# The order of four loads on ScalarE's queue at the start of a fused attention and feed-forward kernel

### What is the reference?

```
q, k, v = x @ Wq.T + bq, x @ Wk.T + bk, x @ Wv.T + bv      # each transposed to (b, 128, 256)
k = causal_conv(k, ssm_k_kernel) + ssm_k_D * k             # by FFT
kv = k * v per pair of channels in a head                  # 8 x 8 products
y = causal_conv(kv, ssm_kernel) + D * kv                   # 16 filters of 256 lags
y = sum(q * y) ; x = layernorm(x + y @ Wo.T + bo)
x = layernorm(x + ffn(x))                                  # 128 -> 512 -> 512 -> 512 -> 128
```

### Which lines change?

The issue of `bqkv` moves from the first to the fourth place on ScalarE's queue. `lags`, `dcol` and `kd` each move one place up. Sizes, destinations and semaphores stay.

```diff
         @block.scalar
         def _(act):
-            act.dma_start(bqkv[:], a["bqkv"].partition_broadcast(P)).then_inc(loaded["bqkv"], 16)
             act.dma_start(lags[:, P - 1:], a["lags"]).then_inc(loaded["lags"], 16)
             act.dma_start(dcol[:], a["dd"]).then_inc(loaded["lags"], 16)
             act.dma_start(kd[P - 32:, :], a["kd"]).then_inc(loaded["kd"], 16)
+            act.dma_start(bqkv[:], a["bqkv"].partition_broadcast(P)).then_inc(loaded["bqkv"], 16)
```

### What does the profiler show before the change?

The page is one execution under the profiler, slowest core; times in us unless marked ns, Lnnn a source line. Parts: engine busy times, 40 slices in busy tenths (PEclk is TensorE's granted clock), DMA queues, the critical chain, the costliest instruction groups (busy, mean ns, idle before and its releaser), DMA issues.

```text
span 173.5 us, 2536 instructions
## 1 busy us (share of the span) xinstructions
PE 164.4 (95%) x790; PEld 132.7 (76%) x790; DVE 124.9 (72%) x258; ACT 99.4 (57%) x163; POOL 79.8 (46%) x88
## 2 busy tenths in 40 slices
PE   6999998999999999999999999999999999999950
PEld 2777575757988875888888888888888888899950
DVE  1349999999999997992537989681499974342641
ACT  2360699011125319646479975768999987773310
POOL 2007699999998994980201442203018610000231
PEclk9999999999999999999999999999999999999997
DMA  4979995011000000000000000000000100000021
GB/s 122 332 250 420 321 258 145 0 20 44 0 0 4 0 0 0 2 0 4 2 0 0 0 4 0 34 26 0 0 4 2 62 0 4 0 0 0 3 95 34
DMA packets 8127, 9.51 MB, mean 55 GB/s; under 512 B 880, under 2 KB 6064, under 8 KB 8112
## 3 DMA queue, kind: packets, MB, share of 16 engines
q1 hardware_dynamic: 7824, 9.06, 16.5%
q10 hardware_dynamic: 288, 0.25, 0.5%
HBM read 8.23 MB, written 1.07 MB: 54 GB/s over the span
## 4 chain that ended last, share of the span: by engine, by line
PE 70%; POOL 13%; DVE 5%; issue 5%; DMA 3%; ACT 2%; POOLq 1%; DVEq 0%; ACTq 0%
PE psum L854 44%; PE psum L814 9%; PE psum L813 6%; POOL kv0a L431 5%; POOL xs_b L419 4%; POOL xs_a L419 3%; DMA wx<-in_first 3%; PE psum L890 2%; PE psum L830 2%; DVE prod_a L610 1%; DVE xs_a L610 1%; DVE tok L595 1%; PE psum L779 1%; PE psum L799 1%; PE psum L777 1%
## 5 line engine op out<-in xcount | busy, mean ns | idle before, releaser
L854 PE MATMUL psum<-hidden,wr 128*128 128x512 f32 (+1 forms) x312 | 67.7, 372 | 0.0
L854 PEld LDWEIGHTS psum<-hidden,wr 128*128 128x128 f32 x312 | 54.2, 189 | 9.7
L669 DVE TENSOR_TENSOR hidden<-ring,hidden 128x512 fp32r<-128x512 f32 x36 | 27.0, 763 | 23.4 <-ACT hidden L556 23.4
L536 ACT ACTIVATE ring<-psum,scales 128x512 f32<-128x512 f32 x44 | 29.8, 687 | 18.8 <-PE psum L854 18.4
L556 ACT ACTIVATE hidden<-ring 128x512 fp32r<-128x512 f32 x44 | 26.7, 629 | 2.7 <-DVE ring L663 2.2
L431 POOL TENSOR_TENSOR kv<-tok,k 128x512 f32<-128x512 f32 x16 | 16.7, 1069 | 19.2 <-PE psum L814 16.8
L629 DVE TENSOR_REDUCE y<-qy 128x64 f32<-128x512 f32 x32 | 20.7, 670 | 0.1
L620 DVE TENSOR_TENSOR qy<-psum,tok 128x512 f32<-128x512 f32 x32 | 20.7, 674 | 0.0
L437 POOL TENSOR_TENSOR hidden<-ring,hidden 128x512 fp32r<-128x512 f32 x8 | 11.9, 1489 | 18.7 <-ACT hidden L556 18.7
L397 POOL TENSOR_SCALAR rstd<-mv 128x4 f32<-128x4 f32 (+1 forms) x9 | 2.5, 276 | 36.3 <-DVE mv L702 29.9
L814 PE MATMUL psum<-kv,toep 128*128 128x256 f32 x64 | 19.0, 379 | 0.0
(11 more groups left out here) (92 smaller groups left out, 237.5 us busy)
## 6 DMA issues: line engine op xcount, KB each, us to landing
w<-in_w SPq DMA_DIRECT2D x4, 704.0 KB, 9.6
toep<-lags_out SPq DMA_DIRECT2D x8, 256.0 KB, 5.5
tok<-in_x SPq DMA_DIRECT2D x4, 256.0 KB, 3.3
wx<-in_xT SPq DMA_DIRECT2D x3, 256.0 KB, 6.1
out_x<-tok SPq DMA_DIRECT2D x3, 256.0 KB, 2.2
spec<-in_spec SPq DMA_DIRECT2D x1, 385.0 KB, 5.0
wx<-in_first SPq DMA_DIRECT2D x1, 320.0 KB, 4.4
out_x<-tok SPq DMA_DIRECT2D x2, 128.0 KB, 2.8
```

The source lines that it names most:

```text
L536: nc.scalar.activation(ring_of(b), src, func, scale=scale).then_inc(act_ready, 1)
L669: v.tensor_tensor(t[:, 1, b[2], :], ring_of(b), t[:, 0, b[2], :].bitcast(F32), ALU.subtract)\
L854: ins = nc.tensor.matmul(out, wt, xt, start=(i == 0), stop=(i == len(todo) - 1))
```

### What were the times without the change?

| | before |
|---|---|
| time, median of 3 runs | 174.65 us (174.60 to 174.68) |
| the profiled execution: its time, its span | 175.32 us, 173.5 us |
| PE busy (share of the span) | 164.4 us (95%) |
| DVE busy | 124.9 us (72%) |
| ACT busy | 99.4 us (57%) |
| POOL busy | 79.8 us (46%) |
| mean granted TensorE clock | 0.993 of full speed |

### Faster or slower?

Slower: a run takes 1.8% more time than it did.

The changed kernel takes 178.36 us (median of 6 runs, 176.83 to 179.60), the kernel before 174.62 us in the same comparison. The ratio is 1.0185, with a 95% interval of 1.0155 to 1.0214: slower, and whether by 2% is open. The ratio leaves out the changed kernel's two longest runs (179.53 and 179.60 us), which lie over 1.5% above its fastest, so it stands for 3.2 us where the medians are 3.7 us apart. The four runs that it rests on spread from 176.83 to 178.74 us, the six of the kernel before from 174.22 to 174.75. The profiled execution took 178.74 us with a span of 176.9 us, 3.4 us over the kernel before in both.

What follows compares the result with a forecast made beforehand. Loads in the first ten microseconds were taken to set the order: bias landing 7.6 + additions 1.12 + 0.29, with gaps about 9.1 us against 8.69, delays the end 0.4 us. Forecast 175.05 us, range 174.5 to 175.7.

Steps and rivals of the forecast that it cites:

- no earlier than that, by about 7.6 us in the likeliest case: ScalarE's queue, fourth place: the 192 KB bias, issued at 2.11 us, lands no earlier than kd's 7.7 us, likeliest about 7.6 us.
- the sum: VectorE before the spectrum: landing 7.6 + bias additions 1.12 + kd addition 0.29, with small gaps about 9.1 us, against 8.69.
- VectorE's 0.4 us: End of VectorE's kd addition: about 9.1 us against 8.69, making the spectrum, its coefficients and VectorE's products 0.4 us later.
- what lies behind the spectrum is passed on in full: From spectrum to kernel end: coefficients and VectorE's products follow on the chain without slack, so all 0.4 us reaches the end.
- nothing is gained by lags and D: The earlier lags and D loads gain nothing, as their store waits for ScalarE's order.
- The other side: First loads: bias lands at 6.6 us, costing nothing; first load lands up to 0.4 us earlier; kernel takes 174.3 us.

### Why was the prediction wrong?

The forecast was 175.05 us, 0.4 us slower, with a range up to 175.7 us; the kernel took 178.36 us. The direction came out right, and the path from the bias over VectorE and the spectrum to the end was right; the size was too small by a factor of eight to nine.

**Main cause.** The bias broadcast lands too late, because it is issued at 2.1 us, after SyncE's queue has issued its spectrum load of 385 KB and as it issues another part of x, and moves in their company. In the profile of the changed kernel it landed at 10.0 us and not at 5.2, and VectorE, TensorE and the filter's spectrum waited for it; VectorE's first product started at 15.98 and not at 12.05 us. Two runs show it. With SyncE's queue held after its second load, the same load from the same place landed in 3.3 us and not in 7.9 (the time of that kernel, 176.49 us, was set by the later parts of x, which were held too). With the bias in second place, issued at 1.16 us ahead of the spectrum load, the kernel took 174.66 us and the loss was gone. Its place in its own queue is not the main cause: first in its queue but issued at 2.17 us it still landed at 8.8 us (the kernel took 176.91 us, but there all of ScalarE's work was held with it, so only the landing counts). Nor is the broadcast: read as 128 rows from the fourth place, the kernel took 177.75 us. How the cost divides into the loads ahead of the bias and those beside it is open. The later parts of x came late in the same company, but did not set the time: ScalarE was done with copying them at 11.80 us, and the spectrum that it copies next was ready only at 14.36 us.

**The step that failed: "no earlier than that, by about 7.6 us in the likeliest case".** The landing of kd, 16 KB from the fourth place at 7.7 us, was taken as that of 192 KB from there, "with the same bytes ahead of and in it" (and the 7.6 us lie even before the 7.7 that were to be the earliest). The order of the bytes was not the same. In the kernel before, ScalarE's queue had moved 0.21 MB by 5.2 us, the bias and lags, mostly beside the first load, and only kd's 16 KB were left. In the changed kernel it had moved 0.03 MB by 5.1 us, nothing of the bias; when kd, now third, landed at 6.8 us it had moved 0.13 MB, about half of the bias; the whole 0.23 MB were through at 9.6 us, against the spectrum, idft and three parts of x on SyncE's queue. The landing was 10.0 us, 2.4 us beyond the term of the sum; in three other profiles with the bias fourth and SyncE's queue not held it was 8.4 to 9.0 us. Here the small load's row showed about when its queue was reached, and not when a large load in its place was through.

**A slack that the sum put at nothing.** It passed VectorE's 0.4 us on to the spectrum in full. In the kernel before the addition of kd ended at 8.69 us, but TensorE's matmuls on the spectrum began at 9.08 us, behind its own projections. In the changed kernel the addition ended 2.68 us later (11.37 us) and the matmuls began 2.34 us later (11.42 us): 0.34 us were slack. With the predicted end of the addition at 9.1 us the spectrum would have been less than 0.1 us late by this estimate, so a landing at 7.6 us would hardly have shown: that the forecast came out on the slower side owes something to luck.

**The step that was missing: the clock.** The sum put nothing for a change in TensorE's own work on the spectrum, 1.36 us in the kernel before. In the profile of the changed kernel TensorE first idled for 4.1 us, its granted clock was 0.50 from 11.3 to 14.6 us, and the six pairs of matmuls took 2.94 us and not 1.36: 1.58 us of the 3.9. It does not happen in every profile: after an idle time of 1.8 us, with the bias read as 128 rows, five of the six pairs took 0.22 to 0.24 us and the granted clock stayed at 1.00. Of the six runs of the changed kernel, four had a mean granted clock of 0.980 to 0.987 and took 177.98 to 179.60 us, two 0.996 and 0.997 and took 177.77 and 176.83 us. The pages of the Trainium skill tell of such a fall to 1.2 GHz after an idle stretch (TensorE: Matmul & The Clock Gate, section Part 1: The HAM clock gate), and the trace agrees with its 0.50 after 4.1 us of idle time. A run with filler matmuls kept the pairs at 0.22 us but let them start 1.5 us after VectorE's addition (177.95 us), so the clock's share of the median is only argued.

**Right: what lies behind the spectrum is passed on in full.** The prediction said that a delay of the spectrum reaches the end without slack. The first product started 3.93 us late, and the last step on GpSimd's queue 3.94 us late; a store that took 0.5 us less left 3.4 us of span.

**Right: nothing is gained by lags and D.** The addition of D ran at 4.32 us and not at 6.22, but the store that depends on it was issued at 10.22 us and not at 8.15: ScalarE's order, with its wait for x, sets it.

**The other side** (174.3 us by an earlier first load) had a true half. The first load took 2.8 us and not 4.4, a gain four times what was allowed for, and TensorE started its projections before 4.6 us and not at 5.13, and ended them at 7.3 and not at 9.08 us. It bought nothing, since the bias had become the last to come.

By the Trainium skill (DMA: Bandwidth & Descriptors, section Issuing engines are not separate DMA queues), transfers run on the same 16 engines and interleave whichever engine issued them. The runs agree: the bias took 3.3 us or 7.9 us from the same place in ScalarE's queue, by what SyncE's queue had issued.

### What carries over to other kernels?

In this kernel two issuing queues acted as one line for the transfers' time: place a load by its issue time among the loads of all queues, and by what all of them have issued up to then, not by its place in its own queue. Here 0.9 us of issue time, on the other side of a 385 KB load, was worth over 3 us. Read the landing of a large load from a large load's row, and when a load becomes the last to come, ask what TensorE may lose in clock behind the idle time (here 1.58 us after 4.1 us of it).

### What was not expected?

- The landing of the bias, issued alike at 2.1 us, differed by 1.6 us between profiles with the bias fourth (8.4, 8.65, 9.0 and 10.0 us), and the changed kernel's compared runs spread over 1.9 us; from the second place ten runs lay within 0.8 us. That this is the price of company is not shown: in the same comparison as those ten, 13 runs of the kernel before spread over 2.6 us (174.28 to 176.89).
- First in its own queue, with nothing ahead of it there, the bias had moved next to nothing (0.02 MB on that queue) by 3.3 us after its issue, while SyncE's queue moved 0.78 MB. Turns taken between two queues that both have packets ready would not look like that (it moved 14 packets from 2.2 to 5.5 us, SyncE's queue 406). The Trainium skill (DMA: Bandwidth & Descriptors, section Queues, rings and completion order) describes such turns, packet by packet. What held it before its first packet was not tested.
